# The layout of an intermediate in DRAM: rows by position, with tile loads in eight transfers

## What was changed

The tensor x1 gets the shape batch by row by position, instead of batch by quarter by row by a quarter's positions. A store of a row then writes 4 KB pieces, one for each batch, instead of 1 KB pieces. A tile wants a quarter of the positions on each group of 32 partitions, with rows c and c + 32 beside each other on one partition. Before, the two lay side by side in DRAM, and one transfer loaded a batch into 128 partitions in runs of 2 KB. Now each quarter of each batch is a transfer of its own, into 32 partitions, in runs of 1 KB: eight transfers for each tile instead of two. The waits count 128 instead of 32 for each tile.

```diff
-    x1 = nc.dram_tensor("x1_dram", [B, 4, H, QW], F32, kind="Internal").ap()
+    x1 = nc.dram_tensor("x1_dram", [B, H, L], F32, kind="Internal").ap()
...
-                sp.wait_ge(tile_loaded[BUFS - 1], 32)
+                sp.wait_ge(tile_loaded[BUFS - 1], 128)
...
-                c, t = h % 32, h // 32
-                dst = x1.rearrange("b q (c t) l -> b q c t l", t=2)[:, :, c, t, :]
-                act.dma_start(dst, x_in[h % XBUFS][:, :].rearrange("b (q l) -> b q l", q=4)
-                              ).then_inc(x_stored[h % XBUFS], 16)
+                act.dma_start(x1[:, h, :], x_in[h % XBUFS][:, :]).then_inc(x_stored[h % XBUFS], 16)
...
-                        act.dma_start(xn[s][:, HALF * e:HALF * e + HALF],
-                                      x1[bass.ds(b, 1), :, :, :].rearrange("o q (c t) i -> (o q c) (t i)", t=2)
-                                      ).then_inc(tile_loaded[s], 16)
+                        for q in range(4):
+                            act.dma_start(xn[s][32 * q:32 * q + 32, HALF * e:HALF * e + HALF].rearrange("c (t i) -> c t i", t=2),
+                                          x1[bass.ds(b, 1), :, QW * q:QW * q + QW].rearrange("o (t c) i -> (o c) t i", t=2)
+                                          ).then_inc(tile_loaded[s], 16)
...
-                dve.wait_ge(tile_loaded[s], (pair + 1) * 32)
+                dve.wait_ge(tile_loaded[s], (pair + 1) * 128)
```

## The program it belongs to

```python
B, H, N, L = 128, 64, 64, 1024
x1 = x + conv(x, K) * mask + D * x * mask      # x is [128, 64, 1024]; K[h] is a causal filter of 1024 taps per row h
w  = weight[adapter_ids]                       # weight is [16, 1024, 1024], one matrix for each batch
out = x1 + einsum('bsi,boi->bso', x1, w)       # out is [128, 64, 1024]
```

## The kernel as it stood

| | before |
|---|---|
| time, median of 3 runs | 1307.35 us (1306.9 to 1307.41) |
| the profiled execution's time | 1306.43 us |
| its span | 1304.5 us |
| TensorE matmul busy | 1202.6 us (92%) |
| VectorE busy | 1027.9 us (79%) |
| ScalarE busy | 297.2 us (23%) |
| GpSimd busy | 178.5 us (14%) |
| packets of DMA | 154841, 238.61 MB |

### One profiled run, no edit

The page is one execution under the profiler, slowest core; times in us unless marked ns, Lnnn a source line. Parts: engine busy times, 40 slices in busy tenths (PEclk is TensorE's granted clock), DMA queues, the critical chain, the costliest instruction groups (busy, mean ns, idle before and its releaser), DMA issues.

```text
span 1304.5 us, 22327 instructions
## 1 busy us (share of the span) xinstructions
PE 1202.6 (92%) x6284; PEld 1053.3 (81%) x6285; DVE 1027.9 (79%) x715; ACT 297.2 (23%) x302; POOL 178.5 (14%) x101
## 2 busy tenths in 40 slices
PE   1899999999999969899999899999989996999986
PEld 1899999999999958687788787888867885877765
DVE  7687759975875559999889998949499869949960
ACT  2344433333333301111121111121111111111111
POOL 2000000000000011221221212222211221222120
PEclk9999999999999979899999999999998998999988
DMA  7577878998878568766766767666666756757321
GB/s 198 155 235 228 241 232 264 272 282 283 257 243 259 176 164 208 176 169 167 177 159 171 171 162 169 172 158 157 161 153 147 174 136 153 175 135 166 96 73 43
DMA packets 154841, 238.61 MB, mean 183 GB/s; under 512 B 14114, under 2 KB 112546, under 8 KB 154786
## 3 DMA queue, kind: packets, MB, share of 16 engines
q1 hardware_dynamic: 90882, 134.61, 40.6%
q10 hardware_dynamic: 63904, 103.31, 27.3%
HBM read 170.46 MB, written 70.03 MB: 184 GB/s over the span
## 4 chain that ended last, share of the span: by engine, by line
issue 83%; POOL 6%; DVE 5%; PE 3%; DVEq 1%; POOLq 0%; DMA 0%; SPq 0%; ACT 0%
POOL u_split L380 6%; PE prod_ps L1151 3%; DVE wt L867 2%; DVE wt L863 1%; DVEq L984 0%; DVE turned L858 0%; DVEq L965 0%; DVE raw L856 0%; POOLq L382 0%; DMA c_sb<-in_L_cond_C_dram 0%; POOL big L368 0%; DVE exps L596 0%; DVE small L596 0%; DVE plain L958 0%; DVEq L962 0%
## 5 line engine op out<-in xcount | busy, mean ns | idle before, releaser
L1151 PE MATMUL prod_ps<-wt,u_split 128*128 x3312 | 770.9, 395 | 57.8 <-DVE wt L867 41.8
L1151 PEld LDWEIGHTS prod_ps<-wt,u_split 128*128 128x128 f32 x3312 | 631.9, 191 | 196.4 <-issue 64.4
L1076 PE MATMUL prod_ps<-t_split,u_split 128*128 128x400 f32 (+7 forms) x2304 | 376.1, 320 | 1.4 <-ACT t_split L437 1.4
L1076 PEld LDWEIGHTS prod_ps<-t_split,u_split 128*128 128x128 f32 x2304 | 362.9, 190 | 10.7 <-ACT t_split L437 1.5
L380 POOL TENSOR_TENSOR u_split<-plain,u_split 128x1024 fp32r<-128x1024 f32 x69 | 169.3, 2454 | 1077.0 <-ACT u_split L507 1077.0
L858 DVE STREAM_TRANSPOSE turned<-raw 128x2048 f32<-128x2048 f32 x64 | 262.9, 4107 | 2.2
L867 DVE TENSOR_TENSOR wt<-turned,wt 128x2048 f32 (+1 forms) x64 | 232.5, 3632 | 9.2 <-DVE wt L863 8.8
L958 DVE STREAM_TRANSPOSE plain<-xn 128x1024 f32<-128x1024 f32 x69 | 145.7, 2111 | 92.8 <-POOL u_split L380 86.6
L514 ACT COPY res<-prod_ps 128x1024 f32<-128x1024 f32 x69 | 70.1, 1016 | 484.7 <-issue 311.2
L759 DVE TENSOR_TENSOR u_split<-turned_ps,u_split 128x1024 fp32r<-128x1024 f32 x64 | 78.2, 1222 | 56.0 <-ACT u_split L443 55.9
L507 ACT CAST u_split<-plain 128x1024 fp32r<-128x1024 f32 x69 | 72.8, 1055 | 212.7 <-DVE plain L958 212.7
(11 more groups left out here) (159 smaller groups left out, 114.7 us busy)
## 6 DMA issues: line engine op xcount, KB each, us to landing
raw<-in_L_cond_weight_dram SPq DMA_DIRECT2D x256, 256.0 KB, 4.8
xn<-x_dram ACTq DMA_DIRECT2D x138, 256.0 KB, 2.8
out_dram<-res ACTq DMA_DIRECT2D x138, 256.0 KB
x_in<-in_x_dram SPq DMA_DIRECT2D x64, 512.0 KB, 4.8
strip<-kpad_dram SPq DMA_DIRECT2D x64, 512.0 KB, 5.9
x_dram<-x_in ACTq DMA_DIRECT2D x64, 512.0 KB, 5.7
kpad_dram<-kmat SPq DMA_DIRECT2D x3, 64.0 KB, 3.5
kpad_dram<-kmat SPq DMA_DIRECT2D x2, 32.0 KB, 1.8
```

What stands on the lines that cost most here:

```text
L1076: ins = T.matmul(acc[:, lo:hi], u[:, lhs, m, :], t[:, rhs, lo - P * m:hi - P * m], start=(m == 0 and (lhs, rhs) == (0, 0)), stop=(P * m + ...
L1151: ins = T.matmul(prod_ps[:, s, HALF * half:HALF * half + HALF], u_split[s][:, lhs, c, :], wt[:, bass.ds(at_buf + at_w, HALF)], start=(c == ...
```

## On the chip

New time over old: 1.0226, so slower.

| | before | after |
|---|---|---|
| time, median | 1307.38 us (1306.9 to 1307.67) | 1336.86 us (1336.2 to 1337.58) |
| ratio to before | 1 | 1.0226, 95% interval 1.0208 to 1.0244 |
| span of the profiled execution | 1304.5 us | 1334.4 us |
| TensorE idle ahead of the tiles' products | 57.8 us | 80.7 us |
| the tiles' products busy | 770.9 us | 778.3 us |

The last two rows account for the loss from TensorE's side: 22.9 + 7.4 = 30.3 us, beside 29.9 us in the span.

The account below looks back on a forecast made before the run. The prediction took TensorE to bind the first stage and VectorE's work to fill the steady tiles' 12.4 us period. Its terms summed as 1307.35 - 1 + 2 + 1 = about 1309 us, between 1301 and 1322.

Parts of the forecast that it names:

- Eight issues: ScalarE's queue in each tile: eight load issues take about 3.4 us where two take 0.86, 2.6 us more.
- The first stage: From 40 to 455 us: TensorE binds, nothing waits for the transfers, so 4 KB stores count for nothing there.
- The handoff: First tile load after last store: first cast at about 476.9 instead of 475.4 us; with the faster store about +1 us.
- The faster store: At the handoff, where the first tile load follows the last store: an estimated 1 us less.
- the period of the steady tiles: Steady tiles: 12.4 us, filled by VectorE's own work of 12.3 us, so 2.6 us more issuing fits into ScalarE's waits.
- the term for the tiles that TensorE paced: Tiles TensorE alone would pace at 11 us find ScalarE with 11.2 to 11.8 us of work: 1 us added in all.
- The waits that were to absorb it: ScalarE's waits for the transposed tile, about 4.2 us in the mean of 45, would take in 2.6 us more issuing.
- The margin: Steady tiles: only some 0.7 us; at 0.55 us an issue instead of 0.43 ScalarE becomes the pacer, about 1318 us.
- The way to the faster side: Ten tiles: later cast moves GpSimd's subtraction off VectorE's; 20 us back at most, half likely, about 1299 us; chance of faster 0.2.

## Looking back

### Why the prediction was wrong

About 1309 us were forecast and 1336.9 came. The main cause of the 2.3%: ScalarE's in-order queue became the pacer of the tiles. Eight issues take 3.70 us of it in each tile where two took 0.86, so one turn of ScalarE (copy a result, cast the next tile, issue stores and loads) needs 11.4 to 11.8 us without any wait, and TensorE needs 10.88 us for a tile. With five more register reads on that queue and every transfer as it was before, the turn was 11.24 to 11.53 us and the kernel took 1326.5 us; with all eight transfers and the result copy cut from 1.02 to 0.21 us (most of the output left out) the turn was 10.63 to 11.13 us and the kernel took 1311.95 us; with the old layout and only the loads split into eight it took 1335.1 us, against 1336.9 for the whole change. TensorE meets ScalarE's delay in two places: its waits for ScalarE's cast rose from 3.6 to 13.4 us in the tiles, and its waits for the next weight matrix from 41.8 to 49.3 us, as VectorE's turns wait for tiles that ScalarE hands over late.

Point by point:

- The first stage was counted as nothing gained, since TensorE is busy there in every microsecond. Right: it is busy for 205.00 of 205 us after the change too, with the DMA share down from 0.81 to 0.78.
- The handoff was put at +1 us. About right: the first cast came 1.2 us later and the first result copy 1.65 us. The faster store gave 0.34 us (from the start of VectorE's merge of the last row to the first load issue 5.04 us, before 5.38), where 1 us was estimated. That the sum still fits is partly luck: that merge began 0.64 us earlier (463.94 against 464.58 us), which was not forecast.
- Eight issues were put at 3.4 us, 2.6 us more per tile, and ScalarE's work at 11.2 to 11.8 us. Right in size: 3.70 us, 2.84 more, and 11.4 to 11.8 us.
- The step that failed is the next one: that VectorE's 12.4 us are the period of the steady tiles, that ScalarE's waits of 3 to 4 us would absorb the issuing, and that tiles paced by TensorE would lose 1 us in all. The 12.4 us were read in one stretch of about eight turns, and they were the pace of ScalarE and VectorE there, not of TensorE. TensorE ran on while ScalarE fell behind it: the nine tiles from 647.74 us took 98.20 us and the fifteen from 808.45 us 163.49, 10.9 us each, and between them it paused only for 4.76 and 1.20 us. Over the 29 turns from 642 to 961 us ScalarE's mean before was 11.01 us, next to TensorE's 10.88: after a run of slow turns ScalarE caught up with turns of 8.56 and 8.98 us. With 11.4 to 11.8 us as its usual turn it cannot catch up. It fell back by 15.1 us in those 29 turns, and by 7.4 and 6.2 us in two shorter stretches of the same kind, from ScalarE's copy of the result of tile 46 to that of tile 50 and from tile 55 to 59 (of 0 to 68). So the term for the tiles that TensorE paced, put at 1 us without a count of them, was about 29 us; it holds the waits for the cast and those for the weights.
- The waits that were to absorb it did shrink, from 187.9 to 55.0 us in total. That a wait is there in the mean does not say that it is there in the tiles where a turn is short.
- The margin was given as an issue of 0.55 us at which ScalarE becomes the pacer, with 1318 us. It was 0.46 us (3.70 / 8), and ScalarE was the pacer already; what counted was 11.6 against TensorE's 10.88 us, not against VectorE's 12.3.
- The way to the faster side did occur. The cast came later and GpSimd's subtraction moved off VectorE's, whose busy time fell from 232.5 to 206.5 us. It paid in the stretch where the 12.4 us were read: ScalarE's turns there, from tile 17 to 27, are 11.6 us in the mean where they were 12.3, its lateness shrinks from 11.6 to 4.2 us, and TensorE's wait of 4.76 us for weights at 750.71 us is gone. The tiles behind it cost far more, and over the whole VectorE's waits for GpSimd rose from 86.6 to 136.0 us, as it now waits for tiles that ScalarE hands over late. With three reads more on ScalarE, where the turn stayed at 10.3 to 10.6 us, VectorE's subtractions took the same 206.6 us and the kernel was 0.17% faster (0.07 to 0.27%), which fits with a small part of that gain; that link was not tested.

The Trainium skill, "Perfetto Trace Analysis", section "What "DMA-bound" means", names the issuing engine's sequencer, filled with DMA slices, as one of the things that bind a kernel on DMA. The trace agrees in part: the issuing, not the moving, was the cost, as the loads land 2.0 us after issue and two tiles ahead of their use; but issuing is at most 6.9 us (3.70 for the loads, 3.20 for the stores) of a turn of 11.46 us, and the rest is copies, casts and register reads.

### What to carry to other kernels

An engine that issues transfers has a turn of its own, busy time plus issuing plus register reads, and its shortest turn belongs beside the pace of the engine that should bind; here 8.8 us against 10.9 left 2 us per tile, and 2.84 were spent. Take the shortest turn and the mean over a whole phase, not the period of one window, because a queue that catches up after slow tiles needs its slack in exactly the tiles where it doesn't wait. Ask of a period that you read which engine's it is: here TensorE ran on at 10.9 us a tile beside turns of 12.4. And look for a late queue's cost at other waits too: here nearly half of it showed as waits for weights that another engine makes. A split of one transfer into many is cheap only on a queue with that slack.

### What the runs showed of the hardware

A transfer whose pattern begins with a short dimension was slow, and I had not expected it. The short packets (under 512 B) that the page counts rise by 414 x 16 = 6624 from before (14114) to after (20738) for 414 transfers more, 16 for each. Two more kernels kept the new layout and cut the loads of a tile across the rows, into four transfers (1354.2 us) or six (1478.9 us). There a transfer begins with the quarters, four or two of them, and the pages count 13010 in both kernels:

```profile
DMA packets 146827, 238.62 MB, mean 176 GB/s; under 512 B 13010, under 2 KB 114002, under 8 KB 146770
```

```profile
DMA packets 146826, 238.61 MB, mean 161 GB/s; under 512 B 13010, under 2 KB 114002, under 8 KB 146770
```

With 16 for each of 552 transfers taken off, 20738 - 8832 = 11906 remain for all else, so 1104 are left for these loads: 276 x 4 with four transfers, and 138 x 4 + 276 x 2 with six. It fits that such a transfer ran on only as many DMA engines as its first dimension has steps, four or two of sixteen, which would also be why VectorE waited 129.3 and 320.8 us for loads issued two tiles ahead. That is worked out from the packet counts; no view shows the engines one by one. The Trainium skill, "DMA: Bandwidth & Descriptors", section "Why a DMA increments its semaphore by 16 and not by 1", states the rule: the engines used are the largest number up to 16 that divides the slowest dimension (of size over 1) of both patterns, and each of them writes its own increment of the semaphore at the end. By that rule 4 and 2 engines follow, as the packets have it, and 16 for the eight transfers of the change, which begin with 32 rows.

An issue also costs by its pattern, in the median: 323 ns for 32 partitions and 343 ns for 128 partitions of 2 KB, but 588 ns for 128 partitions in four groups, in the kernel with four transfers. So the number of issues alone did not give the queue time.
